# Counting the edges of each node pair as byte matrices, and propagating with them

**Profile.** The page is one execution under the profiler, slowest core; times in us unless marked ns, Lnnn a source line. Parts: engine busy times, 40 slices in busy tenths (PEclk is TensorE's granted clock), DMA queues, the critical chain, the costliest instruction groups (busy, mean ns, idle before and its releaser), DMA issues.

```text
span 6231.8 us, 130876 instructions
## 1 busy us (share of the span) xinstructions
PE 3979.6 (64%) x50652; PEld 3152.5 (51%) x50653; DVE 4245.2 (68%) x7827; ACT 2474.5 (40%) x4309; POOL 4108.3 (66%) x3876
## 2 busy tenths in 40 slices
PE   8355555555555543566767666666649988876664
PEld 7255554333333332454545555454448877766664
DVE  5555556666666664465656665656678889989898
ACT  2000000000000002455555555555559988877774
POOL 3777777777777776777777777777751112167774
PEclk7555555555555555555555555555579999988887
DMA  4566322222222221444444444444436666678885
GB/s 162 200 202 202 79 57 56 63 56 55 55 55 56 54 50 35 74 79 75 79 78 77 78 77 78 77 78 76 76 82 199 197 194 193 193 205 209 206 208 128
DMA packets 1349048, 693.62 MB, mean 111 GB/s; under 512 B 1045475, under 2 KB 1148271, under 8 KB 1348289
## 3 DMA queue, kind: packets, MB, share of 16 engines
q1 hardware_dynamic: 1243521, 574.10, 37.6%
q0 software_dynamic: 104896, 110.96, 7.8%
HBM read 556.06 MB, written 128.65 MB: 110 GB/s over the span
## 4 chain that ended last, share of the span: by engine, by line
POOL 50%; issue 17%; DVE 14%; DMA 11%; PE 7%; ACT 1%; SPq 0%; DVEq 0%; POOLq 0%; ACTq 0%
POOL by_src L850 26%; POOL ring L839 24%; DMA rb<-dst_rows 9%; DVE meta_b L2469 5%; PE ps L1392 2%; DVE meta_b L2461 2%; DMA ring<-h_table,meta_b 2%; PE ps L1303 1%; PE ps L1005 1%; DVE meta_b L2587 1%; PE ps L1370 1%; DVE ring L2593 1%; DVE ring L2587 1%; PE ps L992 0%; DMA by_src<-meta_a,row_src 0%
## 5 line engine op out<-in xcount | busy, mean ns | idle before, releaser
L839 POOL DMA_INDIRECT ring<-h_table,meta_b x1616 | 1700.3, 1052 | 533.5 <-issue 482.5
L850 POOL DMA_INDIRECT by_src<-meta_a,row_src x1612 | 1677.1, 1040 | 518.8 <-issue 488.1
L1171 PE MATMUL ps<-ring,WX 128*128 128x48 bf16 x2188 | 416.6, 237 | 978.7 <-DVE row_src L2104 978.6
L2469 DVE TENSOR_TENSOR meta_b<-big,meta_a 128x1152 bf16<-128x1152 bf16 x1092 | 1022.0, 936 | 1.0 <-PE ps L1392 1.0
L1209 PE MATMUL ps<-meta_a,w1T 40*48 40x256 f32 x806 | 430.3, 636 | 699.1 <-ACT meta_a L1442 613.8
L1171 PEld LDWEIGHTS ps<-ring,WX 128*128 128x128 bf16 x2188 | 365.2, 167 | 1000.2 <-DVE row_src L2104 1000.1
L1434 ACT ACTIVATE until_sorted<-until_sorted,halfpi 128x1612 f32<-128x1612 f32 x1 | 1.6, 1637 | 1988.6 <-DVE until_sorted L1803 1988.6
L1552 ACT ACTIVATE meta_b<-ps 128x441 bf16<-128x441 f32 (+1 forms) x1638 | 733.3, 568 | 106.3 <-PE ps L1370 102.3
L2226 DVE TENSOR_TENSOR meta_a<-ps,meta_a 128x192 f32<-128x192 f32 x403 | 143.2, 355 | 839.7 <-ACT meta_a L1450 498.9
L1392 PE MATMUL ps<-meta_b 128*128 128x144 bf16 (+1 forms) x6126 | 580.0, 243 | 164.0 <-DVE meta_b L2469 164.0
L1512 ACT ACTIVATE rb<-rb,place_c 128x1152 int16<-128x1152 int16 x478 | 594.4, 1244 | 179.0 <-DMA rb<-dst_rows 158.8
(11 more groups left out here) (329 smaller groups left out, 8763.6 us busy)
## 6 DMA issues: line engine op xcount, KB each, us to landing
rb<-dst_rows SPq DMA_DIRECT2D x819, 288.0 KB
rb<-src_rows SPq DMA_DIRECT2D x273, 288.0 KB
by_src<-default SPq DMA_DIRECT2D x44, 1456.0 KB
meta_a<-by_src SPq DMA_DIRECT2D x273, 216.0 KB, 3.6
rb<-lo_rows SPq DMA_DIRECT2D x202, 256.0 KB
meta_a<-in_attrT SPq DMA_DIRECT2D x402, 80.0 KB
ring<-h_table,meta_b POOLq DMA_INDIRECT x1616
by_src<-meta_a,row_src POOLq DMA_INDIRECT x1612
```

Source lines behind the costliest of these rows:

```text
L839: pool.indirect_dma_start(ring[:, gg % RING, j, 0:width], None, table, bass.IndirectOffsetOnAxis(ap=index(g * GROUP + j), axis=0)) \
L850: pool.indirect_dma_start(by_src, bass.IndirectOffsetOnAxis(ap=row_src[:, t:t + 1], axis=0), rec[:, q % RECS, j, :], None).then_inc(s_sc[q ...
L1171: mm = pe.matmul(acc_of(FROM[T] + h, FEAT), hot_w[:, g % 2, h, :, j], rows, start=False, stop=False, skip_group_check=True)
L2469: dve.tensor_tensor(ohS_n[:, m % 3, :, :], lo[:, n * SG:(n + 1) * SG][:, None, :].to_broadcast([P, P, SG]), place_of, ALU.is_equal).then_i ...
```

**Old kernel.**

| | before |
|---|---|
| time, median of 3 (us) | 6219.18 |
| profiled execution: its own time / its span (us) | 6233.68 / 6231.8 |
| PE busy (us, share) | 3979.6 (64%) |
| DVE busy | 4245.2 (68%) |
| ACT busy | 2474.5 (40%) |
| POOL busy | 4108.3 (66%) |
| HBM read / written (MB) | 556.06 / 128.65 |

**Reference program.**

```python
src = jnp.concatenate([_s, _d, _loop]); dst = jnp.concatenate([_d, _s, _loop])   # sorted by dst
# layer 2: softmax over the edges of each dst, weighted sum, ELU
ex = jnp.exp(logits - seg_max[dst]); a = ex / seg_sum[dst]
rst = jax.ops.segment_sum(soft_label[src] * a[:, None], dst, num_segments=N)
# layer 3: two propagations over the edges and one loop for each node
deg = jax.ops.segment_sum(jnp.ones(r.shape), r, num_segments=n)
dinv = jnp.where(deg > 0, jax.lax.rsqrt(deg), 0.0)
w = dinv[r] * dinv[c]
for _ in range(2):
    x = jax.ops.segment_sum(w[:, None] * x[c], r, num_segments=n)
# layer 4: gate = silu(edge_attr @ W1.T + b1) @ W2.T + b2, times h[dst], summed by src
```

**Change tried.** During the attention pass a second one-hot matrix of each cell (`ohK_n`) is made, and its product with `ohS_n` is the cell's 128 x 128 matrix of edge counts. ScalarE writes these as bytes, and they are stored in DRAM (`blocks`), 1,152 bytes a partition for each step. Each propagation then runs in six super-columns of nine source buckets: 49 blocks each, of 128 x 1,152 bytes (less in the last), loaded with six slots, widened to bf16 alternately by VectorE and ScalarE into four slots, and multiplied with the node rows straight into the PSUM sums. `hidden` now writes both halves to one PSUM bank, as bank 5 takes the counts.

```diff
+SUPER = 9
+STARTS = tuple(range(0, N_BUCKETS, SUPER))
-        STARTS = (0, 8, 16, 24, 32, 40, 46)
+        blocks = dram("blocks", (N_BUCKETS * P, PER_SRC * P), U8)
@@ SyncE
+            def blocks_store(a):
+                sp.wait_ge(s_blke, BLKE + min(3 * a + 3, ROUNDS))
+                for d, j0, j1, at in pieces(a):
+                    sp.dma_start(blocks[d * P:(d + 1) * P, j0 * P:j1 * P], blk_out[:, a % 3, at * P:(at + j1 - j0) * P]) \
+                        .then_inc(s_blkw[a % 3], 16)
+                    if 0 <= n - 4 < SGROUPS:
+                        blocks_store(n - 4)
-            for m in range(SGROUPS, 4 * SGROUPS):
+            for b in range(N_BLOCKS):
+                _, _, s0, ns, d, own = block_of(b)
+                if b >= 6:
+                    sp.wait_ge(*made(b - 6))
+                    sp.wait_ge(s_bl[b % 6], loaded_by(b - 6))
+                sp.dma_start(blk_8[:, b % 6, 0:ns * P], blocks[d * P:(d + 1) * P, s0 * P:(s0 + ns) * P]).then_inc(s_bl[b % 6], 16)
...
@@ TensorE
+                def count_cells(r):
+                    a, u = divmod(r, SG // TRIO)
+                    pe.wait_ge(s_ohs, a + 1)
+                    pe.wait_ge(s_blke, BLKE + r)
+                    for i in range(min(TRIO, CELLS - r * TRIO)):
+                        mm = pe.matmul(bank(5, P, at=i * P), ohS_n[:, a % 3, :, u * TRIO + i], ohK_n[:, a % 2, u * TRIO + i, :],
+                                       start=True, stop=True)
+                    mm.then_inc(s_blk, 1)
+                def propagate(g):
+                    for b in range(g * N_BUCKETS, (g + 1) * N_BUCKETS):
+                        _, _, s0, ns, d, own = block_of(b)
+                        pe.wait_ge(*made(b))
+                        for j, to in [(j, j) for j in range(ns)] + [(ns, d - s0)] * own:
+                            mm = pe.matmul(sums(to), blk_h[:, b % 4, j * P:(j + 1) * P], (XP if k == 0 else XQ)[:, d, 0:w],
+                                           start=False, stop=False, skip_group_check=True)
+                        mm.then_inc(s_bp, 1)
-                            mm = pe.matmul(bank(3 * (m % 2) + u, width(m), at=j * width(m)), ohT_n[:, m % 3, at:at + P],
-                                           (XP if k == 1 else XQ)[:, cell_dst(T), 0:width(m)], start=True, stop=True)
@@ ScalarE
+                def blocks_out(r):
+                    act.wait_ge(s_blk, r + 1)
+                    act.activation(blk_out[:, a % 3, u * TRIO * P:u * TRIO * P + w], bank(5, w), ACT.Copy).then_inc(s_blke, 1)
-                        act.activation(rows_n[:, m % 4, u * TRIO:(u + 1) * TRIO, 0:w],
-                                       bank(3 * (m % 2) + u, TRIO * w).rearrange("p (j w) -> p j w", j=TRIO),
-                                       ACT.Copy).then_inc(s_nev, 1)
+                        act.activation(blk_h[:, b % 4, 0:w], blk_8[:, b % 6, 0:w], ACT.Copy).then_inc(s_bca, 1)
@@ VectorE
+                def build_K(a):
+                    for d, j0, j1, at in pieces(a):
+                        for j in range(j0, j1):
+                            dve.tensor_scalar(ohK_n[:, a % 2, at + j - j0, :], iota_b[:, 0:P], lo_k[:, d % 8, j:j + 1], None,
+                                              ALU.is_equal)
-                for m in range(SGROUPS, 3 * SGROUPS + 2):
-                        build_S(m)
+                for b in range(N_BLOCKS):
+                    if b % 2 == 0:
+                        dve.tensor_copy(blk_h[:, b % 4, 0:w], blk_8[:, b % 6, 0:w]).then_inc(s_bcv, 1)
+                    if d == SUMS_AT and b >= N_BUCKETS:
+                        sums_of(b // N_BUCKETS - 1)
```

More of the change, by code:

```diff
@@ L396, in build @@
         s_early, s_relc, s_emb3 = s_degh, s_mask, s_m2
+        s_blke, BLKE = s_h1p, CHUNKS
+        s_bcv, BCV = s_h1, SLOTS
+        s_bca, BCA = s_h2p, SLOTS
+        s_blkw = s_h2w
+        BLKW = [16 * len(range(i, SLOTS, H2_SLOTS)) for i in range(H2_SLOTS)]
+        s_bl = s_rowe + s_xT[0:3]
+        BL = [16 * len(range(i, GROUPS_IN, 3)) for i in range(3)] + [16 * len(range(i, CHUNKS, XT_SLOTS)) for i in range(3)]
+        s_bp = s_recl[2]
         block = ctx.enter_context(nc.Block())
@@ L449, in turned, with pieces, stored, block_of @@
                 return s_oha, m + 1
[L450 to L453, removed]
+            k = m - SGROUPS
+            return (s_ohd, k // 4 + 1) if by_dve(m) else (s_oha, SGROUPS + k - k // 4 + 1)
         def by_dve(m):
[L457 to L465, removed]
+            return m >= SGROUPS and (m - SGROUPS) % 4 == 3
+        ROUNDS = -(-CELLS // TRIO)
+        def pieces(a):
+            a0, a1 = a * SG, min(a * SG + SG, CELLS)
+            for d in range(a0 // PER_SRC, (a1 - 1) // PER_SRC + 1):
+                t0, t1 = max(a0, d * PER_SRC), min(a1, (d + 1) * PER_SRC)
+                yield d, t0 - d * PER_SRC, t1 - d * PER_SRC, t0 - a0
+        def stored(a):
+            return BLKW[a % 3] + 16 * sum(len(list(pieces(x))) for x in range(a % 3, a + 1, 3))
+        SUPERS = len(STARTS)
+        N_BLOCKS = 2 * SUPERS * N_BUCKETS
+        def block_of(b):
+            g, d = divmod(b, N_BUCKETS)
+            k, c = divmod(g, SUPERS)
+            s0, s1 = STARTS[c], CHUNK_ENDS[c]
+            return k + 1, c, s0, s1 - s0, d, s0 <= d < s1
+        def loaded_by(b):
+            return BL[b % 6] + 16 * sum(1 + block_of(x)[5] for x in range(b % 6, b + 1, 6))
+        def made(b):
+            return (s_bca, BCA + b // 2 + 1) if b % 2 else (s_bcv, BCV + b // 2 + 1)
+        def taken(m):
+            return m + 1
         def cells_due(lag, q):
@@ L512, in build @@
         EXP_IN, ROOT_IN = 3, 14
-        NORM_STEPS = (6, 9, 13)
-        assert all(end_group(b - 1) + NORM_STEPS[2] < SGROUPS for b in CHUNK_ENDS[:-1])
+        SUMS_AT, NORM_STEPS, ROOT_AT = 5, (13, 19, 25), 21
         tile_no2 = VQ[0:SLOTS, SLOTS * FEAT:SLOTS * FEAT + TILES]
@@ L775, in _ @@
                 sp.wait_ge(s_cols[i], 64 * len(range(i, N_BUCKETS, 2)))
-            for m in range(SGROUPS, 4 * SGROUPS):
-                k, n = divmod(m, SGROUPS)
+            sp.wait_ge(s_go, 2)
+            for a in range(SGROUPS - 3, SGROUPS):
+                sp.wait_ge(s_blkw[a % 3], stored(a))
+            for b in range(N_BLOCKS):
[4 more added lines that the diff above has]
+                sp.dma_start(blk_8[:, b % 6, 0:ns * P], blocks[d * P:(d + 1) * P, s0 * P:(s0 + ns) * P]).then_inc(s_bl[b % 6], 16)
+                if own:
+                    sp.dma_start(blk_8[:, b % 6, ns * P:(ns + 1) * P], blocks[d * P:(d + 1) * P, N_BUCKETS * P:PER_SRC * P]) \
+                        .then_inc(s_bl[b % 6], 16)
+            for m in range(SGROUPS, 2 * SGROUPS):
+                n = m - SGROUPS
                 sp.wait_ge(*turned(m - 3))
                 sp.wait_ge(s_rowd[m % 3], 16 * (m // 3))
-                if m == SGROUPS:
+                if n == 0:
                     for i in range(2):
@@ L1347, in _ @@
                 pe.wait_ge(s_rec, QUADS_IN)
-                def width(m):
-                    return XW if m < 2 * SGROUPS else PARTS * FEAT
+                def propagate(g):
+                    k, c = divmod(g, SUPERS)
+                    w = XW if k == 0 else PARTS * FEAT
+                    if g >= 2:
+                        pe.wait_ge(s_nacc, N_BUCKETS + (g - 2) // SUPERS * N_BUCKETS + CHUNK_ENDS[(g - 2) % SUPERS])
+                    sums = lambda j: bank(3 * (g % 2) + j // TRIO, w, at=j % TRIO * w)
+                    for i in range(SUPER // TRIO):
+                        pe.matmul(bank(3 * (g % 2) + i, TRIO * w), zeros_b[:, 0:P], zeros_b[:, 0:TRIO * w], start=True, stop=False,
+                                  skip_group_check=True)
+                    for b in range(g * N_BUCKETS, (g + 1) * N_BUCKETS):
+                        _, _, s0, ns, d, own = block_of(b)
+                        pe.wait_ge(*made(b))
+                        if k == 1 and c == 0:
+                            chunk_ready(1, d)
+                        for j, to in [(j, j) for j in range(ns)] + [(ns, d - s0)] * own:
+                            mm = pe.matmul(sums(to), blk_h[:, b % 4, j * P:(j + 1) * P], (XP if k == 0 else XQ)[:, d, 0:w],
+                                           start=False, stop=False, skip_group_check=True)
+                        mm.then_inc(s_bp, 1)
@@ L1387, in give @@
                             continue
-                        s = k * N_BUCKETS + cell_src(T)
-                        if T % PER_SRC == 0:
+                        s = 3 * N_BUCKETS + cell_src(T)
+                        if T % PER_SRC == 0 and cell_src(T) >= 2:
                             pe.wait_ge(s_nacc, s - 1)
-                        rows = rows_n[:, m % 4, j, 0:width(m)] if k in (1, 2) else uppers(SGROUPS + n, j, FEAT)
-                        mm = pe.matmul(bank(6 + s % 2, width(m)), ohS_n[:, m % 3, :, j], rows,
+                        mm = pe.matmul(bank(6 + s % 2, PARTS * FEAT), ohS_n[:, m % 3, :, j], uppers(m, j, FEAT),
```

(76 more changed lines are left out.)

123 lines of the change are left out of this document (63 added, 60 removed).

**Predicted.** The prediction took VectorE to set the propagations' pace and GpSimd's scatters the attention layer's. It summed 6219 - 400 (propagations) + 60 (attention layer) = 5879 us and predicted 5,870 us, range 5,760 to 6,030.

**After the run.** New time over old: 0.9558, so faster.

The kernel after took 5942.11 us (median of 4 runs, 5934.74 to 5945.71) against 6218.68 us before (4 runs): a ratio of 0.9558, 95% interval 0.9542 to 0.9575, or 277 us less. The profiled executions have spans of 6231.8 and 5940.3 us, 291.5 us apart.

The account below looks back on a forecast made before the run.

Parts of the forecast that it names:

- The saving, 400 us: Propagations: two passes holding about 835 us fall to 435 us, saving 400 us, all on the path.
- the old step of 1.53 us: Propagations before: VectorE sets the pace, its two one-hot builds and their row-broadcast wait taking nearly all of 1.53 us.
- the new pace, 0.74 us a block: Propagations after: 588 blocks at 0.74 us each, 435 us.
- the 77 to 84 ns taken for it: Propagations after: TensorE's time for each of 4,900 matmuls, 377 us at 77 ns or 412 at 84.
- the round figure: Propagations after: 0.74 us a block taken because nothing overlaps perfectly and six slots of load latency may bind.
- Widening: Propagations after: a block costs about 1.26 us to widen; two engines in turn need 0.63 us a block.
- The cost in the attention layer, 60 us: Attention layer, set by GpSimd's scatters: the added counting charged at 0.15 us for each of 403 quads, 60 us.
- On average each engine still fits: Attention layer: with the added compares, evacuations and matmuls each engine still fits, at 75 to 85% busy.
- The nine compares, about 1.2 us: Attention layer: each step gains nine small compares, about 1.2 us.
- The hand-over of the count bank: Attention layer: TensorE and ScalarE exchange one bank three times a step; lengthening steps 2 us or more gives about 6,350 us.
- Stores ahead of the attribute loads: Attention layer: SyncE's stores stand ahead of the attribute loads, named among the reasons for the 60 us charge.

**Why the time came out so.**

**The measured cause.** The kernel is faster because each propagation does one product for a cell instead of two, with nothing built and nothing copied out of PSUM between them, and loads half the bytes: the two propagations fell from 828.5 to 428.8 us. With nearly all of the counting left out and the new propagations kept, the kernel took 5822.9 us against 6209.3 us, a ratio of 0.9375. The counting takes back about 114 us of that, so the whole change comes to 0.9558.

**The saving, 400 us: right in size, wrong in what held the old step.** The prediction named VectorE as the engine that set the old step of 1.53 us. With 7/8 of one of its two builds cut from the kernel before, VectorE's busy share in the propagations fell from 89% to 53%, and they took 817.4 us instead of 828.5. TensorE at 90% and ScalarE at 88% stood right beside it, and so did the loads that broadcast the rows: VectorE then waited 321 us of 700 for them, and the chain of work that ended last ran through them for 83% of that stretch (59% in the kernel before). The change takes work from all three engines and shortens the loads (144 KB a block for 288 KB a step) at once; that much taken from VectorE alone brought 11 us. How the 400 us divide between the engines and the loads stays open, as no run shortened the old loads alone. But they ran at 195 GB/s before and the new ones at 189, so half the bytes took half the time. The forecast of the new pace, 0.74 us a block, was met: 428.8 us over 588 blocks is 0.73. That is in part luck, as its terms came out apart from it: TensorE was busy 355 of 420 us, at 73 ns a product, below the 77 to 84 ns taken for it, and what fills the rest was only allowed for in the round figure. Widening was cheaper than priced, 1,158 ns on ScalarE and 896 ns on VectorE against 1.26 us. Fetching half of each block took the 429 us to 408, so half of the bytes are worth about 21 us. What else stands above TensorE's time there is open.

**The cost in the attention layer, 60 us: too small by half, and put on the wrong mechanism.** It measured 130 us between the traces, 63 in the scatters and 67 in the tail, of which 5 and 6 us were still there with the counting left out. The forecast of 5,870 us came within 72 us of the measured 5,942: the saving was met, and this cost is what it missed by.

- *"On average each engine still fits"* held: VectorE stood at 77%, ScalarE at 66%, TensorE at 75% of 500 us. But GpSimd, the engine that sets this layer, does not get work later, it gets slower. Its scatter took a mean of 1,084 ns instead of 1,036 beside the nine compares, at an unchanged median. With the compares left out (stores, products and evacuations kept) the mean was 1,041 ns and the stretch 2167.3 us, that of before. With the transfers of the stores left out it stayed at 1,084. The compares do not hold a scatter up themselves: 220 that began among them, 0.6 us or more ahead of the one-hot build that follows, took a mean of 969 ns. The scatters that lose are those that begin in the first 0.6 us of that build, one VectorE instruction of 0.81 us with two SBUF inputs. They end 0.83 us after it (median), and there are 220 of them between 2,400 and 4,550 us, against 101 in the kernel before and 92 without the compares. They account for 97 of the 163 us that the scatters took beyond 970 ns each, against 49 of 109 before. The Trainium skill names this case ("SBUF — State Buffer", section "SBUF: two separate sides"): a VectorE instruction with two SBUF inputs keeps a GpSimd instruction that reads SBUF from the port pair that they share. The trace agrees in durations; the port itself is not visible in it. Why more scatters meet the build with the compares ahead of it is open.
- *The nine compares, about 1.2 us*, took 1.55 us beside scatters and 2.96 us in the tail, where two of them waited out GpSimd's subtractions of 0.93 us.
- *The tail* was not in the sum at all. After the last scatter 22 step intervals are left, and with no scatter to hide behind each of them grew from 2.71 to 5.55 us, 62 us. Leaving out the compares gave back 22 us of the 67, leaving out all of the counting 61.
- *The hand-over of the count bank*, charged for the whole layer, costs nothing under the scatters; it is likely part of the 39 us that remained in the tail without compares and went with the rest of the counting. No run took it out by itself.
- *Stores ahead of the attribute loads* do hold TensorE up (174 us of waits for them in 1,250 us, 32 before), off the path. With the transfers of the stores left out it still waited 133 us, and with all of the counting left out 37: most of it is SyncE's wait for the count bytes, not the stores.

**What to carry to other kernels.**

Where three engines stand at 88 to 90% of a stage, none of them is "the" bound: less work on one brought 1% of the stage, less on all and half the bytes halved it. Look then at what the busy shares leave out, the chain that ended last: here it ran through loads for 59% of the stage. When work is hidden under a stage that another engine sets, ask two more things than whether the busy shares still fit: does the added instruction slow that very engine down, by itself or by moving another one (GpSimd beside VectorE above all), and how many steps run after it has finished, with nothing to hide behind. And try the form of an instruction on the clock: one wide compare had less busy time than nine small ones and was no better.

**What the runs showed of the hardware.**

- A GpSimd indirect DMA that begins with or during a VectorE instruction with two SBUF inputs was held up by it. With the one-hot build (0.81 us, the DMA beginning in its first 0.6 us) it ended 0.83 us after the build's end, in 101 cases before and 220 after; with one compare of 1,349 ns it ended 0.84 us after that (241 cases; all three are medians). It takes 0.97 us otherwise. Compares of 0.24 us with one SBUF tensor did not hold it up (mean 969 ns over 220).
- The other way round, nine such compares took 1.55 us beside the indirect DMAs and 2.96 us beside GpSimd's own tensor instructions, where single ones took 0.93 to 0.98 us.
- VectorE widened 128x1152 bytes to bf16 in 896 ns, faster than ScalarE (1,158 ns). The Trainium skill ("VectorE: DVE Perf Modes", section "Mode 4×_2P — both tricks at once") names 8-bit packing as one of two things that would take VectorE beyond its fastest mode, and says that trn2 does not support it there for fp8. The Trainium skill's "SBUF — State Buffer" (section "SBUF: two separate sides") states 0.96 GHz for VectorE's ports; by an estimate from it, one element a cycle would take 1,200 ns. 896 ns is faster than that, so bytes do not run at one element a cycle.
- TensorE's granted clock in the attention layer was 0.51 of the full 2.4 GHz before, near its lower level of 1.2 GHz, and 0.59 after, with its busy share up from 69% to 75%; with the counting left out it was 0.52. GpSimd, which does not wait for TensorE there, set the time at either clock.
